# Cross attention and routed experts on one core: value products in one block, shift rows behind it, maxima eight tiles ahead

## Chip, core and metric

The kernel runs on one core of one Trainium2 chip. The metric is the device time of one execution in microseconds. A core has TensorE for matmuls (PE, with PEld for its weight loads), VectorE (DVE), ScalarE (ACT), GpSimd (POOL) and SyncE (SP), which issues most of the DMAs. The engines run side by side, each takes its own instructions strictly in order, and they meet only in semaphores.

## What is computed

The reference, cut to what matters (B=4 batches, 256 queries, 512 keys, width 128, 16 heads of width 8; 8 experts of inner width 256 and a shared one):

```python
energy = jnp.einsum('nqhd,nkhd->nhqk', q, k)          # q = layernorm(x), k = v = ctx
energy = jnp.where(mask == 0, -1e20, energy)
attn = jax.nn.softmax(energy / np.sqrt(D), axis=3)
out = jnp.einsum('nhqk,nkhd->nqhd', attn, v).reshape(N, Lq, H * D)
x = x + out @ W_out.T + b_out
xt = layernorm(x)
# scores = softmax(xt @ gate_w.T); the best 2 of 8 experts by scores + gate_bias
y = sum(mlp(xt, w1[e], w2[e], w3[e]) * combine[:, e]) + mlp(xt, sw1, sw2, sw3)
x = x + y                                              # mlp: (silu(x w1) * (x w3)) w2
```

## The kernel before

**Attention in 16 steps.** Step n handles four heads (group g) of batch b, with n = 4b + g. A step has four tiles u = 0 to 3 of 128 keys. The exponential needs the row maximum of its scores. So each score is computed twice, on TensorE in bfloat16 parts: first with queries as rows, from which VectorE takes the maximum over the keys (`row_max`, L859, mask added on the way), later with keys as rows, for ScalarE's exponential (L528).

**The maxima** of a tile are two units, each a pair of 51x512 matmuls (`max_unit`, L1163) into one PSUM bank and one VectorE instruction that reads it. They are issued LOOK tiles ahead of the tile in whose place they stand, LOOK = 7. Three banks (RING) hold the units and the small operations in turn: an operation waits until the one three places earlier has been read (`taken(earlier[...])`, planned by `settle`).

**The shift.** When the eight maxima of a step are there, GpSimd splits them into three bfloat16 parts (`shift_parts`, L695, L697, L699, L701) and writes them as extra rows of the queries. TensorE transposes these (operation "shift", L1113), ScalarE copies them into `q_st` (L465), and the score matmuls of the step (L1204) then yield score minus maximum. `scores_free` waits for that copy. Behind the scores, four matmuls with the identity add the mask (L1218).

**The values.** `values(n - 1, ...)` (L1233) multiplies the probabilities of the step before with the values, four matmuls for each tile of keys. They stand in two blocks of two tiles, in tiles 0 and 1 of step n (`VALUES_AT`). ScalarE copies the sum (`pv_copy`), in tile 3 TensorE transposes it (L1242), and VectorE divides it (`normalize`, L868, L872). The sum stays in one bank, PVB, so a step's value products wait for the normalisation of the step before (`on_ok`).

**Small operations** (`misc_ops`) stand at a tile of a step, at place "a" ahead of the value products or "b" behind them: "shift" for the next step; "turn", the transposes of half the queries of the next batch (L1105), with ScalarE's copy; for the batch before: "oT" (L1117), "wout", the output projection (L1123), "xT", the normalised rows transposed (L1127), and "gate" (L1133). Behind "wout" VectorE adds the residual (L878) and takes layernorm statistics (L816, L819). The masks are converted on VectorE (L834, L842).

**GpSimd's queue** in step n is: shift parts of step n+1, then for g = 0 layernorm and high query parts of the next batch, for g = 1 the low query parts (L660 to L665), then `deviation` (L614, L616) and `center` (L626) of the residual of the batch before, which wait for the statistics; for g = 2 and 3 values, keys and rows; last, in steps 3, 5, 7, 9, 11 and 13, the low parts of an expert's weights (`w_low`, L726). ScalarE makes their high parts (`w_high`, L501) at `HIGH_AT`. The experts follow behind step 15.

Of the kernel before, what the change touches and what calls it, by code (L numbers as in the profile page):

```python
# [30 lines left out]
B, SQ, D, SK = 4, 256, 128, 512  # L31
# [3 lines left out]
STEPS = B * GROUPS  # L35
KT = SK // P
# [20 lines left out]
CG = 2  # L57
# [14 lines left out]
IN_PLACE = W_SLOTS  # L72


LOOK = 7
TILES = KT * STEPS


# [32 lines left out]
def build(nc, x, ctxT, ctx, mask, maskT, wo, bo, gateT, gbias, ffn, cst, idb, outT, comb):  # L111
    with ExitStack() as st:
# [44 lines left out]
        oT = xhat[1][:].rearrange("p t d -> p (t d)")  # L157
# [36 lines left out]
        MAXB, PVB, MISC = 4, 6, 7  # L194
# [5 lines left out]
        def units(n, u):  # L200

            first = CG * (KT * n + u + LOOK)
            return range(min(first, CG * TILES), min(first + CG, CG * TILES))

        def max_bank(n, w, c):

            tile = KT * n + w
            if tile < LOOK:
                return (2 if tile % 2 else MAXB) + c
# [28 lines left out]
        max_scored, max_taken = sem("max_scored"), sem("max_taken")  # L238
# [31 lines left out]
        def misc_ops(n, u, place):  # L270
            b, g = divmod(n, GROUPS)
            at = (g, u, place)
            ops = []
            if (u, place) == (1 if n else 2, "b") and n + 1 < STEPS:
                ops.append(("shift", n + 1))
            if b + 1 < B:
                ops += {(1, 3, "b"): [("turn", 2 * b + 2)]}.get(at, [])
            if b:
                ops += {(1, 0, "b"): [("oT", b - 1)], (1, 1, "a"): [("wout", b - 1)], (2, 0, "b"): [("xT", b - 1)],
                        (2, 3, "a"): [("gate", b - 1)]}.get(at, [])  # L280
            if (n, u, place) == CWT0:
                ops.append(("cwT", 0))
            return ops
# [3 lines left out]
        CWT0 = (GROUPS * 3 + 3, 0, "b")  # L287
        MASKS_AT = [(1, 0), (3, 0), (7, 0)]
        TURNED_AT = [(2, 0), (6, 0), (10, 0)]
        VALUES_AT = {0: (0, 1), 1: (2, 3)}  # L290
        TURN_AT = 3
        HIGH_AT = [(2, 3), (4, 3), (6, 3), (8, 3), (10, 3), (12, 3)]
        LOW_AT = [3, 5, 7, 9, 11, 13]
        misc_all = [("turn", 0), ("turn", 1), ("shift", 0)]
        for n in range(STEPS):
# [5 lines left out]


        home, earlier = {}, {}
        holder = {MISC: None, MAXB: ("max", CG * (LOOK - 1)), MAXB + 1: ("max", CG * LOOK - 1)}

        def settle(op, bank):
            home[op], earlier[op], holder[bank] = bank, holder[bank], op
# [126 lines left out]
        def _(act):  # L434
# [87 lines left out]
            for n in range(STEPS):  # L522
                for u in range(KT):
# [15 lines left out]
                    if (n, u) in HIGH_AT:  # L539
                        w_high(HIGH_AT.index((n, u)))  # L540

# [534 lines left out]
        def _(pe):  # L1076
# [112 lines left out]
            def scores_free(n, u):  # L1189
                if u == 0:  # L1190
                    pe.wait_ge(shift_ok, n + 1)
                if (n, u) == (0, 0):
                    pe.wait_ge(k0_ok, GROUPS)
                if (n, u) == (0, 1):
                    pe.wait_ge(max_taken, CG * (LOOK - 1))
                if KT * n + u >= 2:
                    pe.wait_ge(exp_ok, KT * n + u - 1)

# [25 lines left out]
            def values(n, tiles):  # L1224

                pe.wait_ge(exp_ok, KT * n + tiles[-1] + 1)
                if tiles[0] == 0:
                    pe.wait_ge(v_placed, CG * (n + 1))
                    if n:
                        pe.wait_ge(on_ok, n)  # L1230
                for u in tiles:
                    for j in range(GH):
                        ins = T.matmul(ps[32 * j:32 * j + 32, PVB, 0:SQ], v_st[:, n % GROUPS, u, j, :],  # L1233
                                       prob[n % 2][:, u, j, :], start=(u == 0), stop=(u == KT - 1),
                                       skip_group_check=True)
                if tiles[-1] == KT - 1:
                    ins.then_inc(pv_ok, 1)
# [58 lines left out]
            misc_op("shift", 0)  # L1296
            fill(4)
            max_scores(1, 2)
            pe.wait_ge(cst_in, 16)
            for n in range(STEPS):  # L1300
                for u in range(KT):
                    if (n, u) == (STEPS - 1, 0):
                        taken(holder[MAXB])
                        taken(holder[MAXB + 1])
                        h1(0)
                    if u == TURN_AT and n:
                        transpose_out(n - 1)
                    scores_free(n, u)
                    if (n, u) == (0, 0):
                        for c in range(CG):  # L1310
                            scores(n, u, c)
                        masked(n, u)
                    if n == 0 and u < TURN_AT:
                        fill(3)
                    own = units(n, u)
                    for c in range(CG):
                        if own:
                            max_unit(own[c])
                        if (n, u) != (0, 0):
                            scores(n, u, 1 - c)  # L1320
                    if (n, u) != (0, 0):
                        masked(n, u)
                    if (n, u) == (0, TURN_AT):
                        fill(3)
                    for op in misc_ops(n, u, "a"):
                        misc_op(*op)
                    if u in VALUES_AT and n:
                        values(n - 1, VALUES_AT[u])
                    for op in misc_ops(n, u, "b"):
                        misc_op(*op)  # L1330

# [101 lines left out]
```

## Time and profile before

| | |
|---|---|
| median of 3 runs | 213.38 us (213.32 to 213.52) |
| profiled execution | 213.18 us |
| its span | 211.4 us |
| granted TensorE clock, mean | 0.998 |
| attention, to the start of the last value products | 126.5 us |
| behind it | 84.9 us |

In the tables that follow, a time is the start of an instruction or group in microseconds from the start of the span, and the number behind it its duration. In brackets stands idle time of the engine just ahead and what ended it. The ends of matmuls are modelled, so that neighbours overlap by some hundredths; from start to start is exact. Shares of busy time are means over stages with different limits.

### The profile page before, as it was taken

Reading aid. Unit: us, or ns where it says so; the run is one execution under the profiler, and the core shown is the slowest. Engines: PE = TensorE matmul, PEld = TensorE weight load, DVE = VectorE, ACT = ScalarE, POOL = GpSimd, SP = SyncE. Lnnn points to the kernel's source line nnn. Section 1 sums busy time; section 2 is a strip of 40 time slices with the busy share of each in tenths; the row PEclk is TensorE's granted clock in tenths of the full one; section 3 lists DMA queues with packets and bytes.
Section 4 is the critical chain, followed back from the end, with each engine's and each line's share of the span. In section 5 each row is a group of like instructions: output and inputs, shape, how many; then the busy total and the mean of one; then the engine's idle time right before and its main releaser. Section 6 shows DMA issues by size and latency. Waiting matters only on the chain.

```text
span 211.4 us, 5559 instructions
## 1 busy us (share of the span) xinstructions
PE 197.4 (93%) x2142; PEld 125.1 (59%) x2142; DVE 163.8 (77%) x420; ACT 143.3 (68%) x178; POOL 131.9 (62%) x219
## 2 busy tenths in 40 slices
PE   1899899999999999999999999999899999999992
PEld 1564345454545545555555546788688888888871
DVE  5999988989898898987899600787976557758673
ACT  4773678978788878887888778466744554655541
POOL 6067897798898968937318500697606656477640
PEclk9999999999999999999999999999999999999999
DMA  6735999635058420240000005030004512321003
GB/s 171 255 97 94 279 316 232 179 88 177 3 70 247 111 78 3 53 126 6 0 3 3 0 18 196 18 92 7 2 14 140 176 51 78 120 70 58 0 0 99
DMA packets 18122, 19.70 MB, mean 93 GB/s; under 512 B 4720, under 2 KB 12720, under 8 KB 18096
## 3 DMA queue, kind: packets, MB, share of 16 engines
q1 hardware_dynamic: 17488, 18.95, 32.3%
q10 hardware_dynamic: 608, 0.39, 0.7%
q8 instruction: 17, 0.28, 0.5%
q14 instruction: 9, 0.07, 0.1%
HBM read 14.59 MB, written 0.56 MB: 72 GB/s over the span
## 4 chain that ended last, share of the span: by engine, by line
PE 52%; DVE 22%; POOL 14%; issue 5%; ACT 4%; DMA 2%; POOLq 0%; DVEq 0%; ACTq 0%
PE ps L1248 29%; DVE junk L859 12%; PE ps L1233 8%; PE ps L1163 5%; PE ps L1204 3%; PE ps L1218 3%; POOL xhat L626 2%; PE ps L1113 2%; POOL w_p L726 2%; DMA vN<-in_ctx 2%; POOL q_wide L695 1%; DVE g_p L1025 1%; POOL q_wide L663 1%; DVE prob L1020 1%; POOL q_wide L665 1%
## 5 line engine op out<-in xcount | busy, mean ns | idle before, releaser
L859 DVE CUSTOM_DVE_ANT_0 junk<-ps,mask_b 128x512 bf16<-128x512 f32 x128 | 81.5, 686 | 8.5 <-PE ps L1163 8.4
L528 ACT ACTIVATE prob<-ps 128x1024 f32<-128x1024 f32 x64 | 65.4, 1024 | 16.5 <-PE ps L1218 14.7
L791 POOL TENSOR_TENSOR prob<-prob 128x512 f32<-128x512 f32 x32 | 44.6, 1414 | 37.7 <-ACT prob L546 28.2
L1163 PE MATMUL ps<-k_st,q_st 51*64 51x512 bf16 x256 | 41.7, 392 | 2.3 <-DVE rmax L859 0.8
L1248 PE MATMUL ps<-xn_p,w_p 128*128 128x512 f32 x168 | 42.8, 398 | 0.0
L1204 PE MATMUL ps<-q_st,k_st 51*64 51x256 bf16 x512 | 41.1, 278 | 0.0
L1248 PEld LDWEIGHTS ps<-xn_p,w_p 128*128 128x128 f32 x168 | 30.8, 188 | 6.9 <-issue 0.4
L1233 PE MATMUL ps<-prob,v_st 128*32 128x256 f32 x512 | 34.1, 385 | 0.2 <-ACT prob L528 0.2
L546 ACT ACTIVATE prob<-ps 128x1024 f32<-128x1024 f32 x17 | 17.5, 1029 | 16.7 <-PE ps L1248 12.4
L1163 PEld LDWEIGHTS ps<-k_st,q_st 51*64 51x64 bf16 x256 | 13.6, 104 | 20.3 <-issue 10.6
L1218 PE MATMUL ps<-mask_t,identb 64*64 64x512 bf16 x128 | 24.7, 378 | 0.0
L1218 PE MATMUL ps<-mask_s,identb 64*64 64x512 bf16 x128 | 24.7, 377 | 0.0
L1233 PEld LDWEIGHTS ps<-prob,v_st 128*32 128x32 f32 x512 | 13.4, 109 | 15.0 <-issue 7.7
L1204 PEld LDWEIGHTS ps<-q_st,k_st 51*64 51x64 bf16 x512 | 16.0, 105 | 1.7 <-issue 1.3
L695 POOL CAST q_wide<-rmax 128x8 bf16<-128x8 f32 x16 | 5.7, 354 | 18.0 <-DVE rmax L859 18.0
L1020 DVE TENSOR_TENSOR ps<-prob,ps 128x1024 f32<-128x1024 f32 x11 | 13.5, 1227 | 2.9 <-POOL prob L791 2.5
L1273 PE MATMUL ps<-identb 128*128 128x256 bf16 x48 | 8.8, 323 | 4.5 <-DMA identb<-in_idb 4.5
L1218 PEld LDWEIGHTS ps<-mask_s,identb 64*64 64x64 bf16 x128 | 12.5, 106 | 0.0
L1218 PEld LDWEIGHTS ps<-mask_t,identb 64*64 64x64 bf16 x128 | 12.2, 106 | 0.0
L1248 PE MATMUL ps<-xn_p,k_st 128*128 128x512 f32 x48 | 12.1, 395 | 0.0
L1248 PE MATMUL ps<-k_st,w_p 128*128 128x512 f32 x42 | 11.1, 400 | 0.8 <-DVE k_st L1025 0.8
L465 ACT COPY q_st<-ps 128x512 bf16<-128x512 bf16 x16 | 9.4, 585 | 3.7 <-PE ps L1113 3.5
(139 smaller groups left out, 327.0 us busy)
## 6 DMA issues: line engine op xcount, KB each, us to landing
prob<-comb_dram SPq DMA_DIRECT2D x16, 256.0 KB, 3.2
w_raw<-in_ffn SPq DMA_DIRECT2D x9, 384.0 KB, 3.3
k_st<-k_part SPq DMA_DIRECT2D x36, 64.0 KB
mask_i<-in_mask SPq DMA_DIRECT2D x4, 512.0 KB, 5.4
mask_ti<-in_maskT SPq DMA_DIRECT2D x4, 512.0 KB, 6.1
mask_s<-mask_t SPq DMA_DIRECT2D x8, 128.0 KB, 2.9
vN<-in_ctx SPq DMA_DIRECT2D x1, 768.0 KB, 8.5
kT<-in_ctxT SPq DMA_DIRECT2D x1, 512.0 KB, 8.7
```

Source lines behind the costliest of these rows:

```text
L465: nc.scalar.copy(q_st[b][:, 2 * g:2 * g + 2, :].rearrange("p r q -> p (r q)"), ps[:, home["shift", n], 0:SQ].bitcast(BF16)).then_inc(shift ...
L528: nc.scalar.activation(prob[n % 2][:, u].rearrange("p j q -> p (j q)"), ps[:, bank:bank + 2, :].rearrange("p a q -> p (a q)"), ACT.Exp, sc ...
L546: nc.scalar.activation(sil[v % 2], ps[:, H1(v):H1(v) + MT, :].rearrange("p m t -> p (m t)"), ACT.Silu).then_inc(sil_ok, 1)
L791: G.tensor_tensor(own, own, cb[k % 3], ALU.mult).then_inc(scaled_ok, 1)
L859: V.tensor_tensor_reduce(out=junk[:, (CG * tile + c) % 3, :], in0=ps[:, max_bank(n, w, c), :], in1=mask_b[:, QT * b + t, :], scale=1.0, sc ...
L1020: V.tensor_tensor(product(v), sil[v % 2], ps[:, bank:bank + MT, :].rearrange("p m t -> p (m t)"), ALU.mult).then_inc(gat_ok, 1)
L1163: ins = T.matmul(ps[half:half + RG, max_bank(n, w, c), :], rows(q_st, b, c)[:, 2 * g + i, P * t + half:P * t + half + RG], rows(k_st, b, c ...
L1204: T.matmul(ps[half:half + RG, 2 * (u % 2) + c, SQ * i:SQ * (i + 1)], rows(k_st, b, c)[:, 2 * g + i, P * u + half:P * u + half + RG], rows( ...
L1218: ins = T.matmul(ps[half:half + RG, 2 * (u % 2) + c, :].rearrange("p (i q) -> p i q", i=2), identb[RG * c:RG * (c + 1), 0, RG * c:RG * (c ...
L1233: ins = T.matmul(ps[32 * j:32 * j + 32, PVB, 0:SQ], v_st[:, n % GROUPS, u, j, :], prob[n % 2][:, u, j, :], start=(u == 0), stop=(u == KT - 1),
L1248: ins = T.matmul(ps[:, bank, :], lhs[a], rhs[b], start=start and k == 0, stop=stop and k == 2, skip_group_check=True)
L1273: T.matmul(ps[:, PVB, 0:2 * P], identb[:, 0, :], identb[:].rearrange("p a b -> p (a b)"), start=True, stop=True)
```

## The change

The operations stay the same in kind; most of them are the same in number, too. Their order changes:

- LOOK is 8: maxima are issued eight tiles ahead, and one more tile of them stands ahead of the first step.
- The value products of a step stand in one block in tile 0 of the next step. The last four matmuls have a wait of their own for the last exponential.
- The shift rows for the next step are transposed behind this block, in tile 0 (tile 1 in step 0), instead of behind the second block in tile 1 (tile 2 in step 0).
- "turn" moves from tile 3 to tile 2, "xT" from tile 0 to tile 2 of its step, "gate" from tile 3 of step g = 2 to tile 0 of step g = 3, behind the shift (except in the last batch).
- ScalarE's high parts of the weights move from tile 3 to tile 0 of the same steps.

```diff
-LOOK = 7
+LOOK = 8
@@
-            if (u, place) == (1 if n else 2, "b") and n + 1 < STEPS:
+            if (u, place) == (0 if n else 1, "b") and n + 1 < STEPS:
                 ops.append(("shift", n + 1))
             if b + 1 < B:
-                ops += {(1, 3, "b"): [("turn", 2 * b + 2)]}.get(at, [])
+                ops += {(1, 2, "b"): [("turn", 2 * b + 2)]}.get(at, [])
             if b:
-                ops += {(1, 0, "b"): [("oT", b - 1)], (1, 1, "a"): [("wout", b - 1)], (2, 0, "b"): [("xT", b - 1)],
-                        (2, 3, "a"): [("gate", b - 1)]}.get(at, [])
+                ops += {(1, 0, "b"): [("oT", b - 1)], (1, 1, "a"): [("wout", b - 1)], (2, 2, "b"): [("xT", b - 1)],
+                        ((3, 0, "b") if b < B - 1 else (2, 3, "a")): [("gate", b - 1)]}.get(at, [])
@@
-        VALUES_AT = {0: (0, 1), 1: (2, 3)}
+        VALUES_AT = {0: range(KT)}
@@
-        HIGH_AT = [(2, 3), (4, 3), (6, 3), (8, 3), (10, 3), (12, 3)]
+        HIGH_AT = [(2, 0), (4, 0), (6, 0), (8, 0), (10, 0), (12, 0)]
@@
-        holder = {MISC: None, MAXB: ("max", CG * (LOOK - 1)), MAXB + 1: ("max", CG * LOOK - 1)}
+        holder = {MISC: None, MAXB: ("max", CG * (LOOK - 2)), MAXB + 1: ("max", CG * (LOOK - 1) - 1)}
@@
-                    pe.wait_ge(max_taken, CG * (LOOK - 1))
+                    pe.wait_ge(max_taken, CG * LOOK)
@@
             max_scores(1, 2)
+            max_scores(1, 3)
@@
-                        values(n - 1, VALUES_AT[u])
+                        values(n - 1, VALUES_AT[u][:-1])
+                        values(n - 1, VALUES_AT[u][-1:])
```

TensorE of the kernel before, tiles 0 and 1 of a regular step, from the first half block of value products (L1233) to the shift transposes (L1113):

```order
L1233 MATMUL ps<-prob,v_st 32x256 x8
L1163 MATMUL ps<-k_st,q_st 64x512 x2
L1204 MATMUL ps<-q_st,k_st 64x256 x4
L1163 MATMUL ps<-k_st,q_st 64x512 x2
L1204 MATMUL ps<-q_st,k_st 64x256 x4
L1218 MATMUL ps<-mask_t,identb 64x512
L1218 MATMUL ps<-mask_s,identb 64x512 x2
L1218 MATMUL ps<-mask_t,identb 64x512
L1233 MATMUL ps<-prob,v_st 32x256 x8
L1113 MATMUL ps<-identb,q_wide 128x128 x4
```

TensorE of the changed kernel, tile 0 of the same step:

```order
L1163 MATMUL ps<-k_st,q_st 64x512 x2
L1204 MATMUL ps<-q_st,k_st 64x256 x4
L1163 MATMUL ps<-k_st,q_st 64x512 x2
L1204 MATMUL ps<-q_st,k_st 64x256 x4
L1218 MATMUL ps<-mask_t,identb 64x512
L1218 MATMUL ps<-mask_s,identb 64x512 x2
L1218 MATMUL ps<-mask_t,identb 64x512
L1233 MATMUL ps<-prob,v_st 32x256 x16
L1113 MATMUL ps<-identb,q_wide 128x128 x4
```

The tile of maxima (L1163) and scores (L1204) that stood between the two halves of the value products now comes behind the whole block and the shift.

TensorE of the kernel before in step 5, behind the first half block: oT (L1117), tile 1, the output projection wout (L1123), the second half block, the shift:

```order
L1117 MATMUL ps<-cs,o_nat 128x128 x2
L1163 MATMUL ps<-k_st,q_st 64x512 x2
L1204 MATMUL ps<-q_st,k_st 64x256 x4
L1163 MATMUL ps<-k_st,q_st 64x512 x2
L1204 MATMUL ps<-q_st,k_st 64x256 x4
L1218 MATMUL ps<-mask_t,identb 64x512
L1218 MATMUL ps<-mask_s,identb 64x512 x2
L1218 MATMUL ps<-mask_t,identb 64x512
L1123 MATMUL ps<-wo_sb,xhat 128x128 x2
L1233 MATMUL ps<-prob,v_st 32x256 x8
L1113 MATMUL ps<-identb,q_wide 128x128 x4
```

TensorE of the changed kernel at the same place:

```order
L1113 MATMUL ps<-identb,q_wide 128x128 x4
L1117 MATMUL ps<-cs,o_nat 128x128 x2
L1163 MATMUL ps<-k_st,q_st 64x512 x2
L1204 MATMUL ps<-q_st,k_st 64x256 x4
L1163 MATMUL ps<-k_st,q_st 64x512 x2
L1204 MATMUL ps<-q_st,k_st 64x256 x4
L1218 MATMUL ps<-mask_t,identb 64x512
L1218 MATMUL ps<-mask_s,identb 64x512 x2
L1218 MATMUL ps<-mask_t,identb 64x512
L1123 MATMUL ps<-wo_sb,xhat 128x128 x2
```

The shift of step 6 stood behind oT and wout; now it stands ahead of both.

VectorE around step 7, tile 0, as a difference: the gate's copy (L883) and the mask conversion (L834) among the maxima (L859, each followed by the read of its accumulator):

```order
+L859 ISA rmax 128x1
 L883 COPY lg<-ps 128x16
-L859 ISA junk,rmax<-ps,mask_b 128x512
-L859 ISA rmax 128x1
-L859 ISA junk,rmax<-ps,mask_b 128x512
-L859 ISA rmax 128x1
 L834 TENSOR_SCALAR mask_b<-mask_i 128x1024
```

The gate's copy now stands directly ahead of the mask conversion. GpSimd's order is the same in both kernels.

## Rows read from the trace of the kernel before

**Rows 1.** Table by stretches: length, busy time by engine (instructions), granted clock, DMA.
```profile
core 0: us, PE busy (x) PEld busy (x) DVE busy (x) ACT busy (x) POOL busy (x), PEclk, DMA share, GB/s
29.36:48.88 19.52, 18.79 (x314) 9.69 (x315) 17.30 (x59) 16.29 (x20) 16.31 (x31) 1.00 0.72 179
42.67:48.88 6.21, 6.11 (x102) 3.09 (x103) 5.48 (x23) 4.67 (x5) 5.43 (x10) 1.00 0.36 92
48.88:76.46 27.58, 26.86 (x429) 14.10 (x430) 25.24 (x85) 22.76 (x31) 23.33 (x50) 1.00 0.49 125
76.46:104.04 27.58, 26.85 (x429) 14.10 (x430) 24.72 (x82) 22.70 (x31) 19.29 (x45) 1.00 0.14 37
104.04:117.56 13.52, 13.40 (x208) 6.81 (x209) 12.15 (x45) 11.31 (x16) 6.63 (x16) 1.00 0.01 2
117.56:126.53 8.97, 8.77 (x123) 4.60 (x123) 2.91 (x10) 6.66 (x11) 2.02 (x3) 1.00 0.03 6
```

**Rows 2.** Timeline of TensorE, one regular step: start, us, engine, line, operation, tile.
```profile
42.67 0.38 PE L1113 MATMUL ps<-identb,q_wide 128*128 128x128 bf16 x4 [0.47 <-POOL q_wide L701]
42.99 0.40 PE L1163 MATMUL ps<-k_st,q_st 51*64 51x512 bf16 x2
...
45.41 0.11 PEld L1163 LDWEIGHTS ps<-k_st,q_st 51*64 51x64 bf16 x2 [0.26 <-DVE rmax L859]
...
45.97 1.07 PE L1233 MATMUL ps<-prob,v_st 128*32 128x256 f32 x16
...
46.97 0.40 PE L1163 MATMUL ps<-k_st,q_st 51*64 51x512 bf16 x2
...
47.75 1.07 PE L1233 MATMUL ps<-prob,v_st 128*32 128x256 f32 x16
```

**Rows 3.** Timeline of VectorE in that step, and one mask conversion later.
```profile
43.43 0.69 DVE L859 CUSTOM_DVE_ANT_0 junk<-ps,mask_b 128x512 bf16<-128x512 f32 x1 [0.66 <-PE ps L1163]
...
45.27 0.20 DVE L868 RECIPROCAL rsum<-ps 128x8 f32<-128x8 f32 x1
...
45.65 0.68 DVE L859 CUSTOM_DVE_ANT_0 junk<-ps,mask_b 128x512 bf16<-128x512 f32 x1
...
46.87 0.69 DVE L859 CUSTOM_DVE_ANT_0 junk<-ps,mask_b 128x512 bf16<-128x512 f32 x1
...
68.43 0.69 DVE L834 TENSOR_SCALAR mask_b<-mask_i 128x1024 bf16<-128x1024 int32 x1
```

**Rows 4.** Timeline of GpSimd, steps 4 to 6, with one VectorE row.
```profile
47.63 0.22 POOL L695 CAST q_wide<-rmax 128x8 bf16<-128x8 f32 x1 [0.55 <-DVE rmax L859]
...
54.72 0.23 POOL L701 TENSOR_TENSOR q_wide<-s_rest,q_wide 128x8 bf16<-128x8 f32 x1
...
57.37 0.24 POOL L614 TENSOR_SCALAR vareps<-mv 128x2 f32<-128x2 f32 x1
...
60.85 1.58 DVE L842 TENSOR_SCALAR mask_t<-mask_ti 128x1024 bf16<-128x1024 int32 x1
...
61.82 0.69 POOL L695 CAST q_wide<-rmax 128x8 bf16<-128x8 f32 x1
...
63.17 0.23 POOL L701 TENSOR_TENSOR q_wide<-s_rest,q_wide 128x8 bf16<-128x8 f32 x1
```

**Rows 5.** Chain: oT, wout, gate; timeline: residual, statistics; page: the exponentials.
```profile
108.41 0.37 PE ps L1117 x2
...
109.61 0.64 PE ps L1123 x4
...
119.45 0.54 PE ps L1133 x4
...
55.33 0.42 DVE L878 TENSOR_TENSOR xs<-ps,xs 128x256 f32<-128x256 f32 x1
...
56.31 0.25 DVE L819 BATCH_NORM_AGGREGATE mv<-stat 128x2 f32<-128x6 f32 x2
...
L528 ACT ACTIVATE prob<-ps 128x1024 f32<-128x1024 f32 x64 | 65.4, 1024 | 16.5 <-PE ps L1218 14.7
```

**Rows 6.** Timeline of VectorE near the start: statistics of batch 1.
```profile
21.24 0.48 DVE L816 BATCH_NORM_STATS2 stat<-xs 128x6 f32<-128x128 f32 x2
```

## The prediction

> **What bounds the kernel now.** I read first the table by stretches, cut at the transposes of the shift rows (L1113), which come once a step. The step from 42.67 to 48.88 us, without projection, gate or turned queries, lasts 6.21 us; a batch of four steps lasts 27.58 us, twice the same; the granted clock is 1.00 throughout [rows 1]. TensorE shows 6.11 us busy of 6.21, but matmul ends are modelled, so I go by starts. In the timeline of that step a tile (two maximum units, eight score and four mask matmuls) takes 0.78 us from start to start when nothing holds it (46.97 to 47.75), half a value block of 16 matmuls 1.00 us (45.97 to 46.97), the shift transposes 0.32 us (42.67 to 42.99) [rows 2]. Four tiles, two half blocks, the shift and the two transposes of the output (as long as the two of oT, 0.37 us [rows 5]) make 5.8 us: 0.4 us of the step is waiting. VectorE starts a maximum unit every 0.61 us (two in 1.22 us, 45.65 to 46.87), and stands idle for 0.66 us right behind the shift [rows 3].
>
> So no engine alone sets the step; two rings of waits do. **Ring P**, through GpSimd: from the shift's start to the first maximum on VectorE 0.76 us (42.67 to 43.43), six units with the normalisation among them (0.38 us, 45.27 to 45.65), the last ending at 47.56; GpSimd's four operations from 47.63; next shift at 48.88, 1.32 us behind 47.56 [rows 1 to 4]. 0.76+6x0.61+0.38+0.08+1.32 = 6.20 us against 6.21. **Ring T**, through the three PSUM banks of the maxima: a unit may start on TensorE once the unit three places earlier has been read; the row at 45.41 us shows this wait on a maximum [rows 2]. It is shorter by about 0.15 us. Once a batch ring P gives way to **GpSimd's own queue**: shift parts done at 54.95, query parts to 57.37, then layernorm statistics, centering and weight split, next shift parts done at 63.40: 8.45 us without a pause [rows 4].
>
> **The change in a regular step.** The number of instructions stays, their order changes. Let S be the start of the shift transposes in the changed kernel. The first unit reaches VectorE at S+0.76; from there VectorE is the slower side. The fifth unit (first half of the last tile of those maxima) is read at S+0.76+4x0.61+0.69 = S+3.89. Three places behind it stands the second unit of the next step's tile 0: it starts at S+3.95. From such a unit's start to the value block is 0.56 us (45.41 to 45.97 [rows 2]), and the block is now whole, 2x1.00 = 2.0 us. The next shift starts at S+6.5. GpSimd is ready before: the sixth unit is read at S+3.89+0.38+0.61 = S+4.88, plus 1.32 is S+6.2. So a regular step goes from 6.21 to **6.5 us**. The reason in one line: block, shift and first unit are 3.3 us without a new maximum, and three banks hold 3x0.61 = 1.8 us of VectorE's work; two blocks of 1.0 us could be bridged.
> Mask conversions (0.69 us) and statistics at tile 0 now fall into VectorE's idle time of 1.2 us behind the block's start: costed at nothing; without this cover each would cost its length. The added wait ahead of the block's last four matmuls is for an exponential (1.02 us, ScalarE [rows 5]) that starts over 1.2 us before: nothing. The weight cast moved to tile 0 stands ahead of the next exponential; between nothing and half an exponential a step, I take 0.05 us in alternate steps, since tile 3 is held by the banks till about then anyway.
>
> **The step with the output projection (steps 5, 9, 13).** Before, oT and wout stood ahead of the shift; the statistics of the residual were there at 56.56 us, before GpSimd came to them at 57.37 [rows 4, 5]. Now the shift comes first. From S: shift 0.32, oT 0.37, tile 0.78 and about 0.13 for the shift copy on ScalarE that it waits for, wout 0.64: 2.25. VectorE, done with two units at 2.36, needs 1.23 for residual and statistics (55.33 to 56.56): **S+3.6** [rows 5]. GpSimd had finished the query parts at about S+2.2 and stands idle for 1.4 us; queued behind its waiting instruction are centering, the weight split and the next shift parts, for which TensorE waits. They took 6.03 us (57.37 to 63.40 [rows 4]). Next shift: 3.65+6.03+0.11 = **S+9.8**. By TensorE alone it would be S+8.2. In step 13 no mask conversion holds the first of the four operations (0.22 instead of 0.69 us [rows 4]): S+9.35.
>
> **Other steps of a batch.** Behind the projection step (xT at tile 2) a maximum waits for ScalarE's copy of xT: 6.8. With the gate behind the shift (0.54 us [rows 5]) VectorE's first unit is that much later: 7.05; in step 7 the mask conversion is queued behind the gate's copy, which waits for the gate, and ahead of that unit: 7.45, the conversion being partly in idle time. Regular step, with the cast, 6.57.
> Batch of steps 4 to 7: 6.57+9.8+6.8+7.45 = 30.6 against 27.58: **+3.0**. Next batch, 30.2: **+2.6**. Steps 12 and 13: 6.55+9.35 = 15.9 against 13.52: **+2.4** [rows 1].
>
> **Start.** The eighth tile puts two more units ahead of the statistics of batch 1 (21.24 us [rows 6]), for which GpSimd's first long chain waits: between 0 and 1.22 us, I take 0.65, since GpSimd came about half of that later than they did. The step with turned queries at tile 2 takes 6.5 plus 0.6 (eight transposes, the shift has four in 0.32); the next two 6.55 and 6.5. Sum 20.15 against 19.52 [rows 1]: +0.65. Together **+1.3**.
>
> **End.** From the last shift to the last value block before: 8.97 us [rows 1]. Now one more tile without maxima (0.6) and xT (0.37) stand in it, and the gate waits for the exponential of tile 2 and the copy of xT behind it: 1.55 us more. Then tiles 1 to 3 of step 15 have no value work between them, and exponentials of 1.02 us pace them: 0.25 more. **+1.8**. The expert part behind is not touched.
>
> **Sum.** 1.3+3.0+2.6+2.4+1.8 = 11.1 us. The profiled execution took 213.18 us, so 224.3; the median of the runs shown, 213.38, lies 0.2 above it, less than a measurement of this kernel can tell from no change (0.2%, 0.4 us).
>
> **A rule weighed.** GpSimd's first shift operation took 0.69 us after a mask conversion, 0.22 us otherwise, and the conversion itself 1.58 us against 0.69 elsewhere [rows 3, 4]. The Trainium skill, SBUF — State Buffer, section "Who interferes with whom", says that VectorE in a two-port mode and GpSimd lock each other out for a whole instruction; the trace agrees. By the rule, conversions that now run beside a GpSimd instruction could hold it up: half a microsecond in each of two batches, which would make the sum 12.1. By the row the 0.69 is in the sum already.
>
> **Rivals.** (1) Only the value block costs; GpSimd's pause does not appear because it has idle time there anyhow. Steps of 8.2, 8.2 and about 7.6 instead of 9.8, 9.8 and 9.35, 5 us less: 219.3. Against it: wout stands behind the shift now, and GpSimd's queue is strict. Chance 0.15.
> (2) Faster: the three banks hold enough. If VectorE has over 3.3 us of work in hand when the block starts, TensorE never waits for the rings, and 0.4 us in a step and 1.7 us in a batch (25.9 of work in 27.58) come back: 3.25 batches make 5.5 us, less 1 at the end: 208.7. It is decided where a unit waits for a read (45.41 [rows 2]); against it, VectorE idles behind each shift already. Chance 0.06.
> (3) Neutral: the tile gained by looking eight ahead just pays for the block, a step stays at 6.2 and the projection step finds cover: 213.2. Chance 0.04.
> (4) More is late than I see: in the six steps with a weight cast the exponentials come late by one length, 6x1.02 = 6.1 more: 230.4. Chance 0.08.
> (5) TensorE's clock falls in the new pauses. A step at the lower of its levels (1.2 instead of 2.4 GHz) would last up to twice as long, some 6 us for each of three pauses: 242. The granted clock is 1.00 in every stretch [rows 1]. Chance 0.02.
> The forecast, 222 to 227, has 0.65. The range from 217.5 to 227.5 takes in the forecast and rival 1: 0.8. Chances: faster by over 0.2% 0.07; within 0.2% 0.03; slower 0.90.
>
> **What would show it.** Right: shift transposes 6.5 us apart in regular steps, VectorE idle some 1.2 us before each first unit; three intervals of nearly 9.8 us, in which L614 on GpSimd waits for L819 on VectorE and the shift transposes for L701; batches of 30 us; as long from the last exponential to the end as before. Wrong: intervals of 6.2 or less, L614 not waiting, or the loss behind step 15.

## The result and the profile after

| | us |
|---|---|
| kernel before, median of 4 runs | 213.45 (213.32 to 214.41) |
| changed kernel, median of 4 runs | 226.13 (224.55 to 226.72) |
| ratio | 1.057 (95% interval 1.051 to 1.063) |
| profiled execution, before and after | 213.18 and 226.72 |
| span, before and after | 211.4 and 224.9 |

The change makes the kernel 5.7% slower; 224.3 was forecast, with a range from 217.5 to 227.5. The table by stretches of the changed kernel, cut at the same operations as [rows 1], the shift transposes (L1113) of steps 1, 4, 8, 12 and 14 and the last value products; the second row is one step, number 3:

```profile
core 0: us, PE busy (x) PEld busy (x) DVE busy (x) ACT busy (x) POOL busy (x), PEclk, DMA share, GB/s
30.24:51.14 20.90, 18.74 (x315) 9.85 (x315) 19.11 (x58) 16.02 (x19) 16.13 (x30) 1.00 0.63 172
43.66:51.14 7.48, 6.27 (x107) 3.08 (x103) 7.45 (x21) 4.98 (x6) 5.54 (x9) 1.00 0.62 146
51.14:81.44 30.30, 26.56 (x432) 14.29 (x429) 25.19 (x85) 22.29 (x29) 23.43 (x49) 1.00 0.39 103
81.44:111.16 29.72, 26.57 (x433) 14.29 (x429) 24.41 (x84) 22.17 (x29) 19.47 (x45) 1.00 0.12 33
111.16:127.17 16.01, 12.76 (x211) 7.01 (x207) 13.63 (x45) 11.12 (x16) 6.57 (x15) 1.00 0.01 2
```

The busy times are nearly those of before (TensorE 26.56 us in a batch, 26.86 before); what grew is the time between. The last value products start at 140.08 us, and 84.8 us follow as before, so the whole difference lies in the attention. Term by term:

| stretch | before | forecast | after |
|---|---|---|---|
| start to the shift of step 1 | 29.36 | +0.65 | 30.24, +0.9 |
| steps 1 to 3 | 19.52 | +0.65 | 20.90, +1.4 |
| steps 4 to 7 | 27.58 | +3.0 | 30.30, +2.7 |
| steps 8 to 11 | 27.58 | +2.6 | 29.72, +2.1 |
| steps 12 and 13 | 13.52 | +2.4 | 16.01, +2.5 |
| last shift to last value products | 8.97 | +1.8 | 12.91, +3.9 |
| sum | | +11.1 | +13.5 |

**Regular steps** answer to [rows 2]. Timeline of VectorE (first row) and TensorE at the end of step 11 and the start of step 12:

```profile
107.98 0.69 DVE L859 CUSTOM_DVE_ANT_0 junk<-ps,mask_b 128x512 bf16<-128x512 f32 x1
...
108.73 0.40 PE L1163 MATMUL ps<-k_st,q_st 51*64 51x512 bf16 x2
...
109.29 1.93 PE L1233 MATMUL ps<-prob,v_st 128*32 128x256 f32 x32
111.16 0.40 PE L1113 MATMUL ps<-identb,q_wide 128*128 128x128 bf16 x4
```

The row of 107.98 us is the maximum three places ahead of the unit at 108.73: it is read at 108.67, and the unit starts 0.06 us behind it, as ring T has it. In the regular step 2, where no gate stands behind the shift, the same unit starts 3.97 us behind the shift (37.26 to 41.23; 3.95 forecast). From a unit to the block it is 0.56 us, as assumed; the block takes 1.87 us from start to start, not 2.0. Regular steps last 6.40 us (6.5 forecast, 6.21 before).

**The step with the output projection**, from the shift of step 5 to that of step 6. TensorE:

```profile
57.53 0.40 PE L1113 MATMUL ps<-identb,q_wide 128*128 128x128 bf16 x4
57.77 0.39 PE L1117 MATMUL ps<-cs,o_nat 128*128 128x128 f32 x2
...
59.17 0.71 PE L1123 MATMUL ps<-wo_sb,xhat 128*128 128x128 f32 x4
...
67.42 0.38 PE L1113 MATMUL ps<-identb,q_wide 128*128 128x128 bf16 x4 [1.82 <-POOL q_wide L701]
```

VectorE in the same step (answers to [rows 3] and [rows 5]):

```profile
58.53 0.69 DVE L859 CUSTOM_DVE_ANT_0 junk<-ps,mask_b 128x512 bf16<-128x512 f32 x1 [1.27 <-PE ps L1163]
...
59.92 0.42 DVE L878 TENSOR_TENSOR xs<-ps,xs 128x256 f32<-128x256 f32 x1
...
60.90 0.25 DVE L819 BATCH_NORM_AGGREGATE mv<-stat 128x2 f32<-128x6 f32 x2
```

And GpSimd, first around the shift of step 3, then in step 5 (answers to [rows 4]):

```profile
43.26 1.81 POOL L773 MEMSET k_st<- 128x2048 uint32 x1
45.02 1.16 POOL L635 TENSOR_TENSOR xs<-xs,bo_sb 128x256 f32<-128x256 f32 x1
...
61.24 0.23 POOL L614 TENSOR_SCALAR vareps<-mv 128x2 f32<-128x2 f32 x1 [1.43 <-DVE mv L819]
...
65.71 0.68 POOL L695 CAST q_wide<-rmax 128x8 bf16<-128x8 f32 x1
```

This is the forecast chain, nearly to the number: VectorE idle 1.27 us ahead of its first unit (1.2), GpSimd idle 1.43 us (1.4) until the statistics, which are there 3.6 us behind the shift, its queue for 6.2 us after that, and the next shift 9.89 us behind the last (9.8). It comes three times (9.89, 9.89 and 9.54; 9.8, 9.8 and 9.35 forecast), and each time TensorE stands still for 1.66 to 1.83 us. The waits of the changed kernel (engine, line, waited for: us in total, times, longest):

```profile
DVE junk L859 <- PE ps L1163: 12.3, 12, 2.2
...
POOL vareps L614 <- DVE mv L819: 10.6, 7, 4.0
...
PEld ps L1163 <- DVE rmax L859: 9.5, 24, 1.3
...
PE ps L1113 <- POOL q_wide L701: 6.9, 5, 1.8
```

In the kernel before the weight load of a maximum unit waited for a maximum for 6.0 us in all, and the shift for GpSimd for 1.8 us.

**Two things the forecast did not have.** The first is step 3: 7.48 us instead of 6.5, with VectorE busy for 7.45 of them. Its timeline in step 3:

```profile
43.30 2.31 DVE L834 TENSOR_SCALAR mask_b<-mask_i 128x1024 bf16<-128x1024 int32 x1
45.53 0.67 DVE L859 CUSTOM_DVE_ANT_0 junk<-ps,mask_b 128x512 bf16<-128x512 f32 x1
```

The mask conversion, 0.69 us in [rows 3], took 2.31 us. In the kernel before, the same conversion and GpSimd's memset stood apart, the memset behind:

```profile
40.87 0.69 DVE L834 TENSOR_SCALAR mask_b<-mask_i 128x1024 bf16<-128x1024 int32 x1
...
42.44 1.81 POOL L773 MEMSET k_st<- 128x2048 uint32 x1
```

Now they meet. GpSimd's memset had started 0.04 us ahead of the conversion; the conversion ended about half a microsecond behind the memset's end, and GpSimd's next instruction (L635) took 1.16 us until about half a microsecond behind the conversion's. The second is TensorE's clock behind the third pause (the same columns):

```profile
126.00:128.00 2.00, 0.83 (x20) 0.66 (x24) 1.86 (x6) 0.41 (x1) 0.80 (x4) 1.00 0.00 0
128.00:130.00 2.00, 2.00 (x32) 1.17 (x24) 0.95 (x4) 2.00 (x3) 0.00 (x0) 0.66 0.00 0
130.00:132.00 2.00, 1.97 (x14) 1.41 (x7) 0.18 (x2) 1.41 (x3) 1.47 (x3) 0.50 0.00 0
132.00:134.00 2.00, 2.00 (x6) 1.26 (x4) 0.00 (x0) 0.00 (x0) 0.34 (x1) 0.50 0.04 8
134.00:136.00 2.00, 2.00 (x28) 0.83 (x30) 0.00 (x0) 0.66 (x1) 0.00 (x0) 0.63 0.00 0
136.00:138.00 2.00, 2.00 (x45) 1.08 (x41) 0.00 (x0) 0.89 (x3) 0.00 (x0) 1.00 0.00 0
```

The granted clock is the number behind POOL's. Between 128 and 136 us TensorE ran at the lower of its two levels, 1.2 GHz (0.50), or partly so. The first two pauses of this execution, of 1.82 and 1.83 us, were followed by a clock of 1.00 (up to 72 and 102 us). The four runs had mean clocks of 0.983, 0.981, 0.992 and 1.000, at 226.72, 226.30, 225.96 and 224.55 us: the run at 1.000 is the shortest, and the two with the lowest clocks are the longest.

### The profile page after: what moved, and what is told of

Same layout as the page of the kernel before. It is cut to its first block, busy times and chain, and to the rows that moved or that the text cites. A ratio compares the mean times of both kernels' runs of the same rounds, so it can differ in the third digit from the quotient of the medians.

```text
span 224.9 us, 5564 instructions
## 1 busy us (share of the span) xinstructions
PE 198.5 (88%) x2142; PEld 128.1 (57%) x2142; DVE 166.0 (74%) x420; ACT 141.6 (63%) x178; POOL 131.7 (59%) x219
## 4 chain that ended last, share of the span: by engine, by line
PE 49%; DVE 21%; ACT 11%; POOL 11%; issue 6%; DMA 2%; POOLq 0%; DVEq 0%; ACTq 0%
PE ps L1248 27%; DVE junk L859 9%; PE ps L1233 9%; ACT prob L528 4%; PE ps L1163 3%; POOL xhat L626 3%; PE ps L1218 2%; PE ps L1204 2%; DMA vN<-in_ctx 2%; POOL w_p L726 2%; DVE mask_b L834 1%; PE ps L1113 1%; POOL rstd L616 1%; DVE g_p L1025 1%; ACT q_st L465 1%
## 5 line engine op out<-in xcount | busy, mean ns | idle before, releaser
L859 DVE CUSTOM_DVE_ANT_0 junk<-ps,mask_b 128x512 bf16<-128x512 f32 x128 | 81.0, 685 | 12.5 <-PE ps L1163 12.3
L528 ACT ACTIVATE prob<-ps 128x1024 f32<-128x1024 f32 x64 | 63.8, 1025 | 17.7 <-PE ps L1218 17.1
L1163 PE MATMUL ps<-k_st,q_st 51*64 51x512 bf16 x256 | 42.7, 392 | 7.6 <-DVE rmax L859 3.2
L1248 PE MATMUL ps<-xn_p,w_p 128*128 128x512 f32 x168 | 44.1, 407 | 0.0
L1204 PE MATMUL ps<-q_st,k_st 51*64 51x256 bf16 x512 | 42.8, 282 | 0.3 <-ACT prob L528 0.3
L1233 PE MATMUL ps<-prob,v_st 128*32 128x256 f32 x512 | 31.0, 383 | 0.9 <-DVE o_nat L872 0.6
L1163 PEld LDWEIGHTS ps<-k_st,q_st 51*64 51x64 bf16 x256 | 13.8, 104 | 28.3 <-issue 9.9
L546 ACT ACTIVATE prob<-ps 128x1024 f32<-128x1024 f32 x17 | 17.5, 1030 | 16.2 <-PE ps L1248 14.3
L1233 PEld LDWEIGHTS ps<-prob,v_st 128*32 128x32 f32 x512 | 15.2, 110 | 14.4 <-issue 4.5
L1204 PEld LDWEIGHTS ps<-q_st,k_st 51*64 51x64 bf16 x512 | 17.2, 106 | 2.4 <-ACT prob L528 0.9
L1020 DVE TENSOR_TENSOR ps<-prob,ps 128x1024 f32<-128x1024 f32 x11 | 13.5, 1227 | 3.1 <-POOL prob L791 2.7
L695 POOL CAST q_wide<-rmax 128x8 bf16<-128x8 f32 x16 | 4.4, 278 | 19.3 <-DVE rmax L859 19.3
L472 ACT COPY pv_sb<-ps 128x256 f32<-128x256 f32 x16 | 6.0, 372 | 12.5 <-PE ps L1233 12.5
L1113 PE MATMUL ps<-identb,q_wide 128*128 128x128 bf16 x64 | 6.3, 220 | 6.9 <-POOL q_wide L701 6.9
L1218 PEld LDWEIGHTS ps<-mask_t,identb 64*64 64x64 bf16 x128 | 12.2, 108 | 0.0
```

The lines of the kernel that those rows point to most:

```text
L528: nc.scalar.activation(prob[n % 2][:, u].rearrange("p j q -> p (j q)"), ps[:, bank:bank + 2, :].rearrange("p a q -> p (a q)"), ACT.Exp, sc ...
L546: nc.scalar.activation(sil[v % 2], ps[:, H1(v):H1(v) + MT, :].rearrange("p m t -> p (m t)"), ACT.Silu).then_inc(sil_ok, 1)
L859: V.tensor_tensor_reduce(out=junk[:, (CG * tile + c) % 3, :], in0=ps[:, max_bank(n, w, c), :], in1=mask_b[:, QT * b + t, :], scale=1.0, sc ...
L1020: V.tensor_tensor(product(v), sil[v % 2], ps[:, bank:bank + MT, :].rearrange("p m t -> p (m t)"), ALU.mult).then_inc(gat_ok, 1)
L1163: ins = T.matmul(ps[half:half + RG, max_bank(n, w, c), :], rows(q_st, b, c)[:, 2 * g + i, P * t + half:P * t + half + RG], rows(k_st, b, c ...
L1204: T.matmul(ps[half:half + RG, 2 * (u % 2) + c, SQ * i:SQ * (i + 1)], rows(k_st, b, c)[:, 2 * g + i, P * u + half:P * u + half + RG], rows( ...
```

## The experiments

Theory: the forecast's rings and queue set the time, and a fallen clock is added behind the pauses. Rivals: the block's length alone, the small moves, a late exponential. In what follows an interval is the time from one shift (L1113) to the next. Where a kernel has lines added, numbers behind them are 2 or 4 higher.

**1. The projection ahead of the shift.** Changed kernel:

```diff
+            if b:
+                ops += {(1, 0, "a"): [("oT", b - 1)], (1, 0, "b"): [("wout", b - 1)]}.get(at, [])
             if (u, place) == (0 if n else 1, "b") and n + 1 < STEPS:
                 ops.append(("shift", n + 1))
```

> The changed kernel with one thing else: in steps 5, 9 and 13 oT stands ahead of the value block (place a of tile 0) and wout right behind the block, ahead of the shift rows. Theory 1 (GpSimd's pause is the statistics coming late): L614 no longer waits for L819 by more than 0.3 us in these steps, the interval between shift transposes that was 9.89 us becomes 7.5 to 8.2, the one before it grows by the 1.0 us of oT and wout from 6.39 to about 7.4; net 1.0 to 1.3 us a batch, three times, and with the pauses of TensorE gone its clock stays at its upper level, 2 us more: 220 to 221 us. Rival (GpSimd's queue is that long whatever comes first): the two intervals together stay at 16.3 us and the time at 226.

Measured: 222.14 us (221.97 to 222.87), ratio 1.041 (1.038 to 1.044). GpSimd in step 5:

```profile
61.40 0.23 POOL L616 TENSOR_SCALAR vareps<-mv 128x2 f32<-128x2 f32 x1 [0.62 <-DVE mv L821]
```

Its idle time fell from 1.43 to 0.62 us (below 0.3 was expected), TensorE's pause is gone, and the two intervals of steps 4 and 5 are 7.74 and 7.67 us, 15.41 together instead of 16.28. The median is 4.0 us less than the changed kernel's; 5 to 6 were expected. How much of it was the clock the next run tells.

**2. Pauses filled.** Changed kernel, with 14 added matmuls ahead of TensorE's wait for the shift parts in the three steps with a pause. They write what the shift overwrites:

```diff
                 if what == "shift":
+                    if i in (7, 11, 15):
+                        for _ in range(14):
+                            T.matmul(out[:, 0:2 * P], identb[:, 0, :], ...)
                     pe.wait_ge(sp_ok, i + 1)
```

> The changed kernel with 14 added matmuls of 128x256 bfloat16 into the bank of the shift rows, ahead of TensorE's wait for GpSimd, for the shifts of steps 7, 11 and 15 (the pauses of 1.7 to 1.8 us); they take 1.5 us each, all inside the pauses. Theory (the granted clock fell to 0.50 behind the third pause because TensorE had stood idle in it): the clock is 1.00 throughout, the stretch from the last shift to the last value block 10.8 to 11.0 instead of 12.9 us, and the time 224.4 to 224.8 in every run, like the one run of the changed kernel whose clock was 1.00 (224.55). Rival (the clock falls for another reason, or costs nothing): 226, with runs apart by over 1 us as before.

Measured: 224.38 us (224.23 to 225.30), ratio 1.052 (1.049 to 1.055). The stretch from the last shift to the last value products:

```profile
126.88:137.59 10.71, 9.36 (x139) 5.36 (x138) 2.41 (x9) 7.26 (x11) 1.83 (x3) 1.00 0.01 3
```

10.71 us at clock 1.00, where the changed kernel took 12.91 at 0.74 and the forecast had 10.77. The long intervals stay but for 0.1 us each (9.78, 9.78, 9.44): GpSimd is as late as before, and TensorE goes on a little sooner behind its last part. One of the four runs still had a clock of 0.990 and took 225.30 us, where the expectation had the clock at 1.00 throughout. Filling saves 1.75 us of the median (226.13 to 224.38). About 0.3 of that are the three shorter intervals, so the clock behind the pauses costs some 1.5 us. The projection's place alone costs 2.2 us (224.38 to 222.14), or 2.6 by the intervals of experiment 1.

**3. The memset behind the weight split.** Changed kernel, step 3:

```diff
-                        G.memset(k_st[3][:].bitcast(U32), MINUS_ONES).then_inc(k_preset[3], 1)
...
                     if at == n:
                         w_low(e)
+                if n == 3:
+                    G.memset(k_st[3][:].bitcast(U32), MINUS_ONES).then_inc(k_preset[3], 1)
```

> The changed kernel with GpSimd's memset of k_st[3] in step 3 (L773, 1.81 us) moved from the front of the step's list to its end, behind the weight split. Theory (VectorE's mask conversion of 2.31 us at 43.30 us was held by that memset): the conversion takes 0.7 to 1.3 us, the interval between the third and the fourth shift falls from 7.48 to 6.5 to 6.8 us, the time by 0.7 to 1.0 us from 226.1. Rival (the conversion is slow for its DMA or its own sake): it stays above 2 us and the interval at 7.5.

Measured: 226.21 us (224.60 to 226.60), ratio 1.058. VectorE, then GpSimd:

```profile
43.18 1.25 DVE L834 TENSOR_SCALAR mask_b<-mask_i 128x1024 bf16<-128x1024 int32 x1
```

```profile
43.15 0.73 POOL L635 TENSOR_TENSOR xs<-xs,bo_sb 128x256 f32<-128x256 f32 x1
```

The conversion took 1.25 us beside the shorter instruction, and step 3 fell from 7.48 to 6.42 us, as expected. The total did not move, against the expectation: the clock took it back. Stretches behind the first pause:

```profile
66.00:68.00 2.00, 1.76 (x30) 1.16 (x34) 1.00 (x3) 1.34 (x3) 1.92 (x7) 0.81 0.83 276
68.00:70.00 2.00, 2.00 (x21) 1.06 (x17) 1.54 (x6) 1.97 (x3) 1.86 (x3) 0.50 0.90 282
```

The interval behind that pause was 7.49 us (6.63 in the changed kernel's trace); the mean clocks were 0.976, 0.985, 0.976 and 0.992. The one run of each kernel with a clock of 0.992 took 224.60 us here and 225.96 in the changed kernel. A total that is told without its clock would have cleared the memset.

**4. Both together** (edits 1 and 3).

> The changed kernel with both mended: oT and wout ahead of the shift, and GpSimd's memset behind the weight split in step 3. If the two causes are separate they add up: the fourth interval 6.4 instead of 7.5 us, the pairs around the projection 15.4 instead of 16.3 us; 222.0 less 1.0 = 221.0 us (220.7 to 221.5) with the clock at its upper level. Rival (the time won at the fourth shift is given back at the next wait): 222.

Measured: 220.79 us (220.71 to 220.89), ratio 1.036 (1.034 to 1.037), clocks 0.996 to 1.000. The two gains add up once the clock stays: 1.35 us below edit 1 alone, about the 1.06 of the interval (the kernel before, run beside each, was itself 0.23 us shorter here).

**5. The whole block in the kernel before**, in tile 1:

```diff
-        VALUES_AT = {0: (0, 1), 1: (2, 3)}
+        VALUES_AT = {1: range(KT)}
```

> The kernel before with one thing changed: all value products of a step in one block, in tile 1, ahead of the shift, maxima seven tiles ahead, small operations where they were. Theory (three banks cannot bridge a whole block): here the normalisation stands on the ring of banks too, so a regular step is 0.76+3x0.61+0.38+0.61+0.69 = 4.28 for the unit waited for, plus 0.06, 0.56 and 2.0, 6.9 us instead of 6.21; the steps bound by GpSimd's own queue do not grow; 217 to 220 us. Rival (the block costs nothing, only the order of shift and projection does): 213.4.

Measured: 218.62 us (218.27 to 218.78), ratio 1.024 (1.022 to 1.027). TensorE in a regular step:

```profile
47.24 0.40 PE L1163 MATMUL ps<-k_st,q_st 51*64 51x512 bf16 x2 [0.44 <-DVE rmax L859]
48.32 1.93 PE L1233 MATMUL ps<-prob,v_st 128*32 128x256 f32 x32
50.18 0.40 PE L1113 MATMUL ps<-identb,q_wide 128*128 128x128 bf16 x4
```

Intervals of 6.77 us instead of 6.21. The unit ahead of the block waits for a maximum: the banks cannot bridge a whole block. The block alone costs 5.3 us here (213.35 beside it), nearly half of the forecast sum.

**6. Two half blocks in the changed kernel**, the converse:

```diff
-        VALUES_AT = {0: range(KT)}
+        VALUES_AT = {0: (0, 1), 1: (2, 3)}
```

> The changed kernel with the value products in two blocks of 1.0 us again, in tiles 0 and 1; all else (maxima eight tiles ahead, shift in tile 0, small operations) as changed. By the rings: the second block now stands behind the shift and delays the third maximum unit to S+2.55 on VectorE; units end at S+5.45, plus 1.32 by GpSimd: regular steps of 6.7 to 6.8 us, longer than the 6.40 of the whole block; the 9.9 us intervals stay. 227 to 229 us. Rival (it is the block's length that costs, wherever it stands): regular steps back at 6.2, 223 to 224.5 us.

Measured: 234.56 us (231.49 to 235.28), clocks 0.967 to 0.985; ratio 1.095 (1.090 to 1.101) by the three shorter runs. The trace is of the longest. This is far above both forecasts. Regular steps lasted 6.80 to 6.91 us, nearly as expected, but several others 7.6 to 8.8 (step 3: 8.33). GpSimd's timeline has a queue that the expectation did not have:

```profile
38.63 0.98 POOL L712 COPY v_st<-vN 128x64 f32<-128x64 f32 x2
41.12 0.41 POOL L712 COPY v_st<-vN 128x64 f32<-128x64 f32 x2 [1.50 <-PE ps L1233]
```

L712 places the values of a later step and waits until the last value products have read the old ones. With the second half block behind the shift, GpSimd stands there, ahead of its next parts: 12.2 us in 7 waits, against 0.5 us in the changed kernel. What share of the loss this wait has is not shown, since the clock fell to 0.50 in the 8.33 and the 8.77 us step, though not in the one of 7.59 us. So this edit does not tell the block's share in the changed order.

**7. The small operations back**, in the changed kernel:

```diff
-(2, 2, "b"): [("xT", b - 1)],
-                        ((3, 0, "b") if b < B - 1 else (2, 3, "a")): [("gate", b - 1)]}
+(2, 0, "b"): [("xT", b - 1)],
+                        (2, 3, "a"): [("gate", b - 1)]}
-        HIGH_AT = [(2, 0), (4, 0), (6, 0), (8, 0), (10, 0), (12, 0)]
+        HIGH_AT = [(2, 3), (4, 3), (6, 3), (8, 3), (10, 3), (12, 3)]
```

> The changed kernel with the small moves undone: xT back in tile 0 of its step, gate back in tile 3, weight casts back in tile 3. Theory: they matter little. The interval from shift 7 to shift 8 (7.39 us, the mask conversion queued behind the gate's copy) falls to 6.4 to 6.6, the two before it in each batch grow by 0.3 to 0.5 together; 225 to 226.5 us with the clock's spread. Rival (they carry a part of the loss): 224 or less in all runs.

Measured: 227.96 us (227.47 to 228.66), ratio 1.069 (1.067 to 1.072), above both forecasts. The gate's step fell to 6.40 us as expected, but the step behind each pause took 8.15 and 8.17 us, over a microsecond more than expected. Stretches behind the second pause:

```profile
99.00:101.00 2.00, 1.89 (x32) 1.20 (x28) 1.68 (x5) 1.39 (x3) 0.00 (x0) 0.69 0.51 170
101.00:103.00 2.00, 2.00 (x25) 1.01 (x18) 1.27 (x5) 1.27 (x2) 0.00 (x0) 0.50 0.00 0
```

**8. The same with the pauses filled** (edits 2 and 7), to part the clock from the places.

> The changed kernel with xT, gate and weight casts at their old places, and the 14 added matmuls in the three pauses. It is to say what the interval of 8.15 us behind the first projection step is made of. Theory (partly the clock, which had fallen behind the pause): that interval falls to 7.0 to 7.5 us, the granted clock is 0.995 or more, and the time is 225.0 to 226.5 us, still above the 224.4 of the kernel with filled pauses alone, since xT and the gate ahead of the shift cost something of their own. Rival (the places alone): the interval stays at 8.1 us or more and the time is 227 us or more.

Measured: 224.64 us (224.54 to 225.68), ratio 1.054 (1.051 to 1.057). The interval in question:

```profile
67.45:74.69 7.24, 6.88 (x109) 3.83 (x109) 6.21 (x20) 5.57 (x7) 6.23 (x15) 1.00 0.69 199
```

7.24 us at clock 1.00 instead of 8.15: 0.9 us of it was the clock. The total is 0.4 us below the expected range, with one run at 0.989. Against the kernel of experiment 2 the old places cost 0.26 us, within both ranges. So nearly all of the 1.8 us that the small moves seemed to bring between experiment 7 and the changed kernel was a clock that fell more often, not their places.

**9. Eight tiles ahead alone**, in the kernel before:

```diff
-LOOK = 7
+LOOK = 8
```

with the start and the banks' first holders as in the change.

> The kernel before with LOOK = 8 alone (one more tile of maxima ahead of the first step, everything else as before). Theory (in the kernel before the ring through GpSimd, with the shift transposes at its end, is the slower by 0.15 us a step, and once a batch GpSimd's queue is late): the shift no longer waits, a regular step falls from 6.21 to about 6.05 us and the interval of 7.5 us behind the projection step by up to 1 us; the start pays 0.6 to 1.2 us for the tile; at the end one more tile has no maxima beside it. Time 210.5 to 213 us. Rival (VectorE sets the step in both rings, the tile ahead only moves its work): regular steps stay at 6.15 to 6.21 us, and the time is 213.4 to 214.5 us.

Measured: 218.96 us (218.41 to 220.12), ratio 1.028 (1.024 to 1.032). Neither forecast came: regular steps did fall, to 6.09 and 6.16 us, so ring P was the slower one in the kernel before, by some 0.1 us (0.15 in the prediction), but three steps grew to 8.09, 10.05 and 8.48. TensorE in step 5:

```profile
60.14 0.62 PE L1105 MATMUL ps<-identb,q_wide 128*128 128x128 bf16 x8
62.44 0.40 PE L1163 MATMUL ps<-k_st,q_st 51*64 51x512 bf16 x2 [1.68 <-ACT q_st L458]
```

With one more tile of maxima ahead, those that read the next batch's queries come directly behind the transposes (L1105, tile 3) and wait for ScalarE's copy. The clock fell here, too; stretches behind that pause:

```profile
62.00:64.00 2.00, 1.56 (x24) 0.88 (x28) 0.98 (x3) 0.85 (x2) 1.77 (x6) 0.83 0.10 12
64.00:66.00 2.00, 2.00 (x20) 0.80 (x16) 0.94 (x3) 0.58 (x2) 0.29 (x2) 0.50 0.56 187
```

**10. Eight ahead, with the turned queries in tile 2** (edit 9 and `(1, 2, "b"): [("turn", ...)]`).

> The kernel before with LOOK = 8 and with the turned queries in tile 2 instead of tile 3, everything else as before (two half blocks, shift in tile 1). With LOOK = 8 alone TensorE stood still for 1.5 to 1.7 us three times, since the maxima that read the turned queries came directly behind their transposes. Theory (that wait was the loss, and 8.09 and 10.05 us were its two long intervals): both fall to 6.7 to 7.2 and 8.3 to 8.5 us, unless TensorE then waits for the low query parts on GpSimd; time 214 to 217 us. Rival (one more tile of maxima ahead is worth something once its queries are there): below 212.8 us.

Measured: 214.45 us (214.30 to 215.39, 10 runs) beside 213.37, ratio 1.005 (1.004 to 1.007). The theory holds for two of the three long intervals: 10.05 and 8.48 us both became 7.33, less than expected, and 9 of 10 runs had a clock of 0.996 or more. The 8.09 us of step 1 fell only to 7.90. A batch of four steps now lasts 27.40 us (27.58 before), but the start costs more than three batches give back; in step 1 TensorE waits for the low query parts:

```profile
32.90 0.61 PE L1105 MATMUL ps<-identb,q_wide 128*128 128x128 bf16 x8 [1.27 <-POOL q_wide L665]
```

The shift of step 2 is 2.3 us later than in the kernel before, the last value products 1.35 us.

**11. The small moves alone**, in the kernel before (turn and xT in tile 2, gate in step g = 3, weight casts in tile 0).

> The kernel before with the small operations alone at their new places (turned queries and xT in tile 2, gate behind the value products of step g = 3, weight casts in tile 0). Theory (in the changed kernel these moves gave 1.8 us, most of it because xT and the gate stood ahead of a shift that TensorE went straight on to; before, with value products between, they have cover): within 0.7 us of the kernel before, 212.7 to 214.1 us. Rival (they gain here as they do there): 211.5 to 212.5 us.

Measured: 216.01 us (215.84 to 216.21), ratio 1.012 (1.011 to 1.014), slower than both expected. TensorE in step 1, the same wait:

```profile
32.26 0.44 PE L1105 MATMUL ps<-identb,q_wide 128*128 128x128 bf16 x5 [1.28 <-POOL q_wide L665]
```

That interval grew from 6.69 to 8.28 us; 0.5 us were lost ahead of it, 0.15 in steps 6 and 10, 0.25 in steps 12 and 13, and 0.6 at the end, where xT now stands. The gain on which the expectation built was nearly all the clock of experiment 7.

**12. A weight split one step later in the kernel before**, an attempt to beat it, since GpSimd's queue is late once a batch:

```diff
-        LOW_AT = [3, 5, 7, 9, 11, 13]
+        LOW_AT = [3, 5, 7, 10, 11, 13]
```

> The kernel before with GpSimd's fourth weight split (1.8 us) moved from step 9 to step 10, where GpSimd waits 4.5 us. The chain through GpSimd's queue in step 9 is then 1.8 us shorter; the next limit is TensorE with its ring of banks, whose work in that interval is 7.15 us with the turned queries against 7.52 measured: 0.3 to 0.5 us, 212.9 to 213.1 us. Rival (the queue was no bound there): 213.35.

Measured: 213.07 us (212.61 to 214.05, 12 runs) beside 213.12, ratio 0.9998 (0.998 to 1.001). In the trace the interval fell from 7.52 to 7.07 us; in the times nothing can be told apart. No version here beats the kernel before.

## Why the prediction came out as it did

**Right, by its steps.** The rings: 6.40 us for 6.5, off by the block (1.87 us, not 2.0), with the unit ahead of the block held by the maximum three places earlier, as forecast. The idle VectorE behind block and shift, 1.27 us for 1.2. The projection step, 9.89, 9.89 and 9.54 us for 9.8, 9.8 and 9.35, through GpSimd's wait for the statistics; experiment 1 undoes it and gets back 2.2 us beside the clock. The step with turned queries, 7.02 for 7.1; behind the projection 6.63 for 6.8; with the gate 6.80 for 7.05 and, with the conversion queued behind its copy, 7.39 for 7.45. The experts untouched, 84.8 us. The end at full clock, 10.71 for 10.77 (experiment 2).

**Failed: "Mask conversions (0.69 us) ... costed at nothing".** In step 3 it cost 1.0 us. The text gave the price without cover as the conversion's length, 0.69 us; the row is 2.31. It saw VectorE's idle time, but not what GpSimd does at that moment: the memset, which in the kernel before runs behind the conversion. Its place is in experiment 3, 7.48 to 6.42 us. The weighed rule of the Trainium skill (SBUF — State Buffer, section "Who interferes with whom": with VectorE in a two-port mode, whichever of the two engines comes first keeps the shared ports for a whole instruction) was the right place to look, applied to the wrong instruction: it was priced as GpSimd being held by conversions in each of two batches, and it showed as a conversion held by GpSimd in step 3. The rows agree with it: the memset started first and the conversion ended 0.5 us behind it. With it priced there, the sum would have been about 1 us higher.

**Failed in part: rival 5, "TensorE's clock falls in the new pauses", 0.02.** That the clock was 1.00 in every stretch of before said nothing of pauses that were not there. It falls behind some of the pauses, and costs 0.9 us behind one in the batches and 2.2 us at the end, some 1.5 us in the median. The rival's 6 us for each of three pauses was too much: the fall comes not each time, and where it came it cost 0.9 and 2.2 us.

**Mis-sized: the start.** The eighth tile was given 0.65 us; the shift of step 1 was 0.9 us later. Its own bound of 1.22 holds. In the kernel before, eight tiles ahead with turned queries in time cost 1.1 us at that shift.

**How the sum came out.** 11.1 forecast, 13.5 measured in the profiled executions: +1.0 for the memset, +2.1 at the end, +0.3 for the start and for steps 12 and 13, and -1.0 for regular steps and batches that came out shorter. The two that were missing make 3.1 us, nearly a quarter; that the number still fell near, and that the kernel with filled pauses takes 224.4 us beside a forecast of 224.3, is partly luck, since it has the memset's microsecond in it.

**The other rivals.** Rival 1 (only the block costs, 219.3) is not what the change did: GpSimd's pause appeared. Experiment 4, without that pause and without the meeting of memset and conversion, comes nearest to it, 220.8. Rival 2 rested on banks that hold enough; experiment 5 shows units waiting for maxima. Rival 3's gain from the tile ahead exists, 0.18 us a batch (experiment 10), far too small. Against rival 4: the regular steps, all of which have a cast, last 6.40 us, not one exponential (1.02 us) longer than forecast.

**What stays open.** The shares of the block's length and of the shift's place in the changed order, since each edit of the one moves the other (experiments 5 and 6); and why the clock falls behind one pause and not behind another.

## What to carry to other kernels

Merging short blocks of matmuls into one is safe only as long as the buffers ahead of the reading engine hold more of its work than the block lasts; here three banks held 1.8 us, and a block of 1.9 us with the shift behind it cost 0.2 to 0.6 us in every regular step. When an operation moves, list what the other engines run at its new place, not only whether its own engine is idle there, and what stands in a strict queue behind the one that waits for it: one statistic 1.4 us late held a whole step through GpSimd. Read the granted clock beside every total: a gain of 1 us was hidden by it once, and nearly all of one of 1.8 us was made by it once.

## What the runs showed of the hardware

**TensorE's clock and short pauses.** Five kernels have pauses of TensorE of 1.5 to 2.3 us in the attention (the changed one and experiments 3, 6, 7 and 9): 19 of their 20 runs had a mean clock below 0.993. The kernels of the eight other experiments had that in 6 of 46 runs, although six of them have a pause of 1.3 us. The kernel before, run beside the experiments, had it in 6 of 45, without any pause over 1.2 us there; so there is a share of falls that these pauses do not explain. In the trace of experiment 6 the clock also fell behind a pause of 1.31 us, so length is not all that decides. Filling the pauses with idle matmuls raised the clock in both kernels where it was tried (0.981 to 1.000 became 0.990 to 1.000, and 0.977 to 0.984 became 0.989 to 1.000). This is a count over whole runs; only the traces show that the fall comes in the first microseconds behind a pause.

**A memset on GpSimd holds a conversion on VectorE.** 2.31 us instead of 0.69 behind a memset of 1.81 us that only writes, 1.25 us behind an addition of 0.73 us. The maxima, which read PSUM and the mask, took 0.67 to 0.69 us beside any of them.
